# Early-fusion attention on one core: one key tile for two chunks of queries as the unit of the attention loop

## Chip, cores and metric

One core of a Trainium2 (trn2) chip. The metric is the device time of one execution in microseconds. The kernel before takes 7927.04 us, the median of 3 runs (7918.55 to 7933.26).

## The reference, cut to what matters

```python
h = concat([x @ W_tok + pe, txt], axis=1)          # 8 batches, N = 1152 tokens, C = 128
h = h + attn(layernorm(h)); h = h + ffn(layernorm(h))

def attn(x, w_qkv, w_proj, b_proj, R):             # 8 heads, Dh = 16
    q, k, v = ...
    diff = q[:, :, :, None, :] - k[:, :, None, :, :]
    score = prod(sin(R * diff) / diff, axis=-1)    # R where diff is near 0
    a4 = score ** 4
    attn = a4 / (sum(a4, axis=-1) + 1e-6)
    out = attn @ v
    return out @ w_proj.T + b_proj
```

## The kernel before

Three parts follow one another: tokens, Q/K/V and the powers and sines of each head (`tokens_and_qkv`), the attention (`fast_attention`, L552; `general_attention` is skipped for these inputs) and projection, mixing and feed-forward (`project_and_ffn`). The change is in the attention alone.

**Scores.** For each of 64 heads (8 batches x 8) the 1152 x 1152 scores are products over 16 dimensions. Eight pairs of dimensions are each a matmul of trigonometric features (108 rows deep, f16): `wk` is the stationary side, `wq` the moving one. A ninth factor is an exponential, whose exponent is three f16 matmuls deep (`ex`, 98 rows). So a tile of 128 keys x 384 queries is eight fills of PSUM, one exponent, seven multiplications, and two squarings. Its weights then multiply V (17 columns, the 17th of ones, fp32) and are summed over the 9 key tiles in PSUM (`av_ps`); the sums, `s_out`, are divided later.

**Units and turns.** The queries are in 3 chunks of 384 (`QC`). A unit is two tiles, index k = 0, 1, side by side in PSUM and SBUF (768 columns). A turn of the loop (`step(j, ...)`, w = 0 to 26) does two heads, 2j and 2j+1, in 27 units; the first turn is written out (`step(0, True)`), 31 more are in a hardware loop on each engine. `tile_of` (L535) numbers the 54 tiles in one row: head, chunk, key tile. So a unit's two tiles are mostly neighbouring key tiles of the same chunk; k=0 is summed in the partitions 0 to 16 of `av_ps` and k=1 in 32 to 48 (`LANES`). Each chunk has 9 tiles, an odd number, so both column groups hold a part of its sum, and every other chunk ends in the middle of a unit.

**The engines' order in unit w of turn j** (u = 27j + w), each engine's instructions in the order of the program:
- TensorE (`step`, L802): the exponent of the next unit (`exponent_fill`), fills 0 and 1 of the chain, the weighing of unit w-2 (`weigh`), fill of pair 0 of the next unit, chain fill 2, half of a projection job, chain fill 3, the fill of the last pair of the next unit, chain fill 4, the other half of the job, chain fill 5. Two units of a turn first wait in `head_ready` (L791) for the features, V and exponents of the next head: w=12 (`SECOND` - 1) and w=26.
- ScalarE (L919): `exponent_ahead` (exp, PSUM to SBUF), `read_sums` of w-3, `split_high`, `first_ahead`, `read_sums` of w-2, `square` of w-1, `last_ahead`, `exponent_job`, `square_again`.
- VectorE (L985): six multiplications of PSUM with SBUF, c = 0 to 5 (L997), alternating between `prod` and `expo`; after them the job's rest (L958) and `split_rest` (L966).
- GpSimd (L1047): `complete` of w-1 (L1039: `prod` times `expo`), `multiply` (L1022), `join` of w+1 (L1033: `expo` times `last`), `even` (L1027).
- SyncE (`body`, L682): all loads and stores, in nine steps (`tile`) of three units each.

**Projection jobs.** The exponents of a head come from six jobs (2 sides x 3 chunks): two fp32 matmuls of TensorE (`exponent_part`, L735; each shows as two in the trace) into `feat_ps`, ScalarE's and VectorE's copies into `ex`. `JOBS` (L529) puts them in w=1, 3, ..., 11 for head 2j+1 and w=15, 17, ..., 25 for head 2j+2. The first needs GpSimd's `even` of its side (`EVENS`: w=0, 5, 14, 19) and this the loads of the powers (`load_pows`).

**Features.** In each three units GpSimd multiplies one tile of sines (`multiply`, w%3=0), ScalarE rounds it to f16 (`split_high`, w%3=1), VectorE keeps the rest (`split_rest`, w%3=2), SyncE stores both (`store_feat`) and loads the next. `load_head` (L640) brings a finished head back as `wq` and `wk` (six loads of 648 KB); it waits until the last fill that uses the old head is done.

**Sums.** When a chunk's ninth tile is weighed, ScalarE copies the lower column group to `sums` (L906), VectorE adds the upper one (`add_sums`, L983) and signals `read_out`; TensorE's first weighing of the next chunk waits for it (L780):

```python
if tile == 0 and not (type(j) is int and j == 0 and w == 0):
    pe.wait_ge(read_out, 2 * NQ * j + (UT * w + k) // KT)
nc.tensor.matmul(av_ps[LANES * k:LANES * k + VW, 0:QC], vv[:, par, tile, :], pow4[:, w % RING, k, :],
                 start=(tile < 2), stop=(tile >= KT - 2)).then_inc(weighed, 1)
```

A chunk's last weighing stands in the units w=6, 10, 15, 19, 24 and 28 (w=1 of the next turn). Where it ends on k=0, the weighing with k=1 is moved behind chain fill 4 (`edge`, L806); where it ends on k=1, the wait stands in the next unit.

## Time and profile before

| what | value |
|---|---|
| runs | 7918.55, 7927.04, 7933.26 us |
| the profiled execution, its time | 7921.47 us |
| its span (first to last instruction) | 7919.6 us |
| busy in the span: TensorE (PE) | 5790.8 us, 73% |
| VectorE (DVE) | 5958.7 us, 75% |
| ScalarE (ACT) | 4419.4 us, 56% |
| GpSimd (POOL) | 4701.5 us, 59% |
| DMA | 1140 MB, mean 144 GB/s |
| granted clock of TensorE, mean | 0.856 |

The stages by the first and last chain multiplication of VectorE: before the loop 0 to 1054.7 us, the attention loop 1054.7 to 7273.8, the rest to 7919.6. Busy shares are means over these stages. A wait in brackets is idle time of that engine just before the instruction, with what released it. A matmul's record holds its time in the pipeline, so the records overlap; a few of them are missing.

### The profile page before, as it was taken

To read this page: it belongs to the slowest core of one execution; us is meant where nothing else is said; L and a number is where in the kernel's file an instruction comes from. 1 tells how busy PE (TensorE), PEld (TensorE's weight loads), DVE (VectorE), ACT (ScalarE), POOL (GpSimd) and SP (SyncE) were. 2 spreads that over 40 slices of the span, in tenths; PEclk is the share of its full clock that TensorE was granted. 3 is DMA by queue.
4 is the path that set the end of the run, shared out by engine and by line. 5 is a ranking of instruction groups with operands and counts; after the bars stand their busy time and mean duration, and the time that the engine had idled before them with its cause. 6 is when DMAs were issued, how large, how long until landed. Compare 5 with 4: busy or idle time off the path is not lost. (4 is left out here: it accounts for less than half of the span.)

```text
span 7919.6 us, 101917 instructions
## 1 busy us (share of the span) xinstructions
PE 5790.8 (73%) x25869; PEld 2389.4 (30%) x25869; DVE 5958.7 (75%) x6615; ACT 4419.4 (56%) x5646; POOL 4701.5 (59%) x2208
## 2 busy tenths in 40 slices
PE   1111058888888888888888888888888888887777
PEld 1110023333333333333333333333333333332455
DVE  4334158888888888888888888888888888887444
ACT  3324046666666666666666666666666666664111
POOL 1112147777777777777777777777777777775000
PEclk6555579899999999999999999999999999998676
DMA  6677644444445454455444444454454545444010
GB/s 151 170 178 191 187 153 147 147 148 149 149 150 155 150 156 151 150 151 155 150 147 150 151 148 149 149 154 149 150 151 149 152 151 155 149 150 147 19 28 21
DMA packets 303552, 1140.03 MB, mean 144 GB/s; under 512 B 36909, under 2 KB 67860, under 8 KB 288468
## 3 DMA queue, kind: packets, MB, share of 16 engines
q1 hardware_dynamic: 302932, 1132.57, 48.3%
q8 instruction: 290, 4.75, 0.3%
q14 instruction: 330, 2.70, 0.1%
HBM read 796.23 MB, written 343.39 MB: 144 GB/s over the span
## 5 line engine op out<-in xcount | busy, mean ns | idle before, releaser
L763 PE MATMUL f_slots<-f_wq,f_wk 108*128 108x384 f16 x13828 | 3215.3, 347 | 443.1 <-DVE f_expo L997 207.4
L997 DVE SCALAR_TENSOR_TENSOR f_prod<-f_slots,f_prod 128x768 f32<-128x768 f32 x2592 | 2461.9, 950 | 639.8 <-PE f_slots L763 605.8
L997 DVE SCALAR_TENSOR_TENSOR f_expo<-f_slots,f_expo 128x768 f32<-128x768 f32 x2592 | 2453.5, 947 | 248.7 <-PE f_slots L763 245.3
L1033 POOL TENSOR_TENSOR f_expo<-f_expo,f_last 128x768 f32<-128x768 f32 x865 | 1573.3, 1819 | 1654.7 <-ACT f_last L883 1654.6
L763 PEld LDWEIGHTS f_slots<-f_wq,f_wk 108*128 108x128 f16 x13828 | 1110.1, 101 | 2749.2 <-DVE f_expo L997 866.0
L1039 POOL TENSOR_TENSOR f_prod<-f_prod,f_expo 128x768 f32<-128x768 f32 x864 | 1836.3, 2125 | 50.7 <-DVE f_expo L997 50.5
L754 PE MATMUL f_slots<-f_ex 98*128 98x384 f16 x5190 | 1057.7, 342 | 337.2 <-DVE f_ex L958 115.9
L876 ACT ACTIVATE f_prod<-f_slots 128x768 f32<-128x768 f32 x865 | 701.7, 811 | 936.9 <-PE f_slots L763 929.8
L781 PE MATMUL f_av_ps<-f_pow,f_vv 128*17 128x384 f32 x3456 | 887.3, 538 | 280.0 <-DVE f_sums L983 274.5
L869 ACT ACTIVATE f_expo<-f_slots 128x768 f32<-128x768 f32 x865 | 701.9, 811 | 695.4 <-PE f_slots L754 690.1
L890 ACT ACTIVATE f_pow<-f_prod,f_r 128x768 f32<-128x768 f32 x864 | 804.3, 931 | 413.7 <-POOL f_prod L1039 403.2
L1022 POOL TENSOR_TENSOR f_uu<-f_uu,f_vb 128x1152 f32<-128x1152 f32 x297 | 781.8, 2632 | 75.1 <-DMA f_vb<-s_ktrig 52.7
L754 PEld LDWEIGHTS f_slots<-f_ex 98*128 98x128 f16 x5190 | 506.6, 101 | 766.7 <-issue 309.0
L894 ACT ACTIVATE f_pow<-f_pow 128x768 f32<-128x768 f32 x864 | 723.1, 837 | 0.0
L883 ACT ACTIVATE f_last<-f_slots 128x768 f32<-128x768 f32 x865 | 694.7, 803 | 49.5 <-PE f_slots L763 37.9
L966 DVE SCALAR_TENSOR_TENSOR f_part<-f_uu,f_part 128x1152 f16<-128x1152 f32 x297 | 454.7, 1531 | 75.3 <-ACT f_part L862 75.3
L1027 POOL TENSOR_TENSOR f_evn<-f_evn,f_odd 128x1152 f32<-128x1152 f32 x130 | 418.1, 3216 | 143.6 <-DMA f_evn<-s_qpows 118.2
L743 PE MATMUL f_feat_ps<-f_odd,f_project 128*98 128x384 f32 x780 | 344.1, 524 | 216.8 <-POOL f_evn L1027 211.4
L243 PE MATMUL a_tok_ps<-a_wtok,a_xT 29*128 29x128 f32 x128 | 30.2, 426 | 580.3 <-DMA a_xT<-in_xT 580.3
L437 POOL TENSOR_TENSOR a_pows<-a_pows,a_p 128x1152 f32<-128x1152 f32 x16 | 47.7, 2983 | 646.2 <-ACT a_p L388 620.8
L862 ACT ACTIVATE f_part<-f_uu 128x1152 f16<-128x1152 f32 x297 | 343.0, 1155 | 76.5 <-POOL f_uu L1022 76.5
L853 ACT ACTIVATE f_ex<-f_feat_ps,f_lift 98x384 f16<-98x384 f32 x390 | 226.5, 581 | 268.8 <-PE f_feat_ps L743 266.9
(132 smaller groups left out, 3224.4 us busy)
## 6 DMA issues: line engine op xcount, KB each, us to landing
f_wq<-s_feat SPq DMA_DIRECT2D x195, 648.0 KB
f_wk<-s_feat SPq DMA_DIRECT2D x195, 648.0 KB
s_feat<-f_part SPq DMA_DIRECT2D x396, 288.0 KB, 2.8
f_uu<-s_qtrig SPq DMA_DIRECT2D x301, 216.0 KB
f_vb<-s_qtrig SPq DMA_DIRECT2D x301, 216.0 KB
f_uu<-s_ktrig SPq DMA_DIRECT2D x297, 216.0 KB
f_vb<-s_ktrig SPq DMA_DIRECT2D x297, 216.0 KB
f_odd<-s_qpows SPq DMA_DIRECT2D x66, 576.0 KB
```

What stands on the lines that cost most here:

```text
L754: mm = nc.tensor.matmul(slots[:, AHEAD_SLOT, k, 0:QC], ex[:, par, 1, b, kt], ex[:, par, 0, a, q], start=(n == 0), stop=(n == 2))
L763: mm = nc.tensor.matmul(slots[:, slot, k, 0:QC], wk[:, par, pair, kt], wq[:, par, pair, q], start=True, stop=True)
L781: nc.tensor.matmul(av_ps[LANES * k:LANES * k + VW, 0:QC], vv[:, par, tile, :], pow4[:, w % RING, k, :], start=(tile < 2), stop=(tile >= KT ...
L869: nc.scalar.activation(expo[:, w % RING], slots[:, AHEAD_SLOT, :, 0:QC], ACT.Exp, scale=0.25 / LSCALE ** 2).then_inc(exped, 1)
L876: nc.scalar.activation(prod[:, w % RING], slots[:, AHEAD_SLOT, :, 0:QC], ACT.Copy, scale=GNORM).then_inc(first_copied, 1)
L883: nc.scalar.activation(last[:], slots[:, AHEAD_SLOT, :, 0:QC], ACT.Copy, scale=GNORM).then_inc(last_copied, 1)
L890: nc.scalar.activation(pow4[:, w % RING], prod[:, w % RING], ACT.Square, scale=r_[:, 3:4]).then_inc(squared, 1)
L894: nc.scalar.activation(pow4[:, w % RING], pow4[:, w % RING], ACT.Square).then_inc(squared, 1)
L997: nc.vector.scalar_tensor_tensor(limb, slots[:, CHAIN_SLOTS[c % 2], :, 0:QC], GNORM, limb, ALU.mult, ALU.mult).then_inc(chained, 1)
L1022: nc.gpsimd.tensor_tensor(uu[:, slot, :], uu[:, slot, :], vb[:, slot, :], ALU.mult).then_inc(multiplied, 1)
L1033: nc.gpsimd.tensor_tensor(expo[:, w % RING], expo[:, w % RING], last[:], ALU.mult).then_inc(joined, 1)
L1039: nc.gpsimd.tensor_tensor(prod[:, w % RING], prod[:, w % RING], expo[:, w % RING], ALU.mult).then_inc(completed, 1)
```

## The change

1. `tile_of(w, k)`: a unit is one key tile (w % 9) for two chunks, 2(w//9) and 2(w//9)+1. So a turn has three groups of nine units instead of six runs of nine tiles. In the middle group the two chunks belong to different heads.
2. Each chunk is summed in one column group, from tile 0 to tile 8. `read_sums` is two copies of ScalarE, at w=1 (for the turn before), 10 and 19, between `exponent_ahead` and `first_ahead`; `add_sums` is gone. The stores of the sums go in three pairs.
3. The second head is needed from unit 9: `SECOND` is 9 and `head_ready` stands at w=8 and w=26. The first head is free after unit 17 (`FREE` = 18).
4. `JOBS` and `EVENS` move to the places in the diff; the first job and the first `even` of an odd head are done in the turn before (in the first turn: ahead of the loop).
5. On ScalarE `split_high` goes behind `first_ahead`, and `last_ahead` ahead of `square`. On VectorE `split_rest` goes from w%3=2 to w%3=1.
6. On SyncE `load_pows`, `load_v`, `load_head` and `out_group` move between the steps.

```diff
-SECOND = UNITS // 2
+SECOND = KT
+FREE = 2 * KT
-JOBS = {1: (0, 0), 3: (0, 1), 5: (0, 2), 7: (1, 0), 9: (1, 1), 11: (1, 2)}
-EVENS = {0: 0, 5: 1}
-def tile_of(g):
-
-    return g // HT % 2, g % HT // KT, g % KT
+JOBS = {17: (2, 0, 0), 18: (2, 0, 1), 20: (2, 0, 2), 21: (2, 1, 0), 23: (2, 1, 1), 24: (2, 1, 2),
+        26: (3, 0, 0), 0: (1, 0, 1), 2: (1, 0, 2), 3: (1, 1, 0), 5: (1, 1, 1), 6: (1, 1, 2)}
+EVENS = {2: (1, 1), 15: (2, 0), 19: (2, 1), 24: (3, 0)}
+ROUNDS = (2, 1)
+def tile_of(w, k):
+
+    chunk = 2 * (w // KT) + k
+    return chunk // NQ, chunk % NQ, w % KT
...
-                            sp.wait_ge(chain_filled, MULS * (STEP * (m - 1) + (STEP if par else SECOND + 1)))
+                            sp.wait_ge(chain_filled, MULS * (STEP * (m - 1) + (STEP if par else FREE)))
...
-                            sp.wait_ge(weighed, HT * (h - 1))
+                            sp.wait_ge(weighed, UT * (STEP * (m - 1) + (STEP if par else FREE)))
...
                             if tile == 0:
-                                if not first:
-                                    out_group(j - 1, 4)
-                                load_pows(2 * j + 1, 1)
                                 load_head(2 * j + 1, j, 1)
                             if tile == 1:
                                 if not first:
-                                    out_group(j - 1, 5)
+                                    out_group(j - 1, 2)
                                 load_v(2 * j + 1, j, 1)
                             if tile == 2:
                                 load_pows(2 * j + 2, 0)
                             if tile == 3:
+                                load_pows(2 * j + 2, 1)
+                            if tile == 4:
                                 out_group(j, 0)
-                            if tile == 4:
+                            if tile == 6:
+                                load_head(2 * j + 2, j + 1, 0)
+                            if tile == 7:
                                 out_group(j, 1)
-                                load_pows(2 * j + 2, 1)
-                            if tile == 6:
-                                out_group(j, 2)
-                                load_head(2 * j + 2, j + 1, 0)
                                 load_v(2 * j + 2, j + 1, 0)
-                            if tile == 7:
-                                out_group(j, 3)
                                 load_pows(2 * j + 3, 0)
-
+                            if tile == 8:
+                                load_pows(2 * j + 3, 1)
...
-                    def weigh(j, w, k):
-
-                        g = (UT * w + k) % (2 * HT)
-                        par, _, tile = tile_of(g)
-                        if k == 0:
-                            pe.wait_ge(squared, 2 * (STEP * j + w + 1))
-                        if tile == 0 and not (type(j) is int and j == 0 and w == 0):
-                            pe.wait_ge(read_out, 2 * NQ * j + (UT * w + k) // KT)
-                        nc.tensor.matmul(av_ps[LANES * k:LANES * k + VW, 0:QC], vv[:, par, tile, :], pow4[:, w % RING, k, :],
-                                         start=(tile < 2), stop=(tile >= KT - 2)).then_inc(weighed, 1)
+                    def weigh(j, w):
+
+                        pe.wait_ge(squared, 2 * (STEP * j + w + 1))
+                        if w % KT == 0 and not (type(j) is int and j == 0 and w == 0):
+                            pe.wait_ge(read_out, UT * (NQ * j + w // KT))
+                        for k in range(UT):
+                            par, _, tile = tile_of(w % STEP, k)
+                            nc.tensor.matmul(av_ps[LANES * k:LANES * k + VW, 0:QC], vv[:, par, tile, :], pow4[:, w % RING, k, :],
+                                             start=(tile == 0), stop=(tile == KT - 1)).then_inc(weighed, 1)
...
+                        for k in range(UT):
+                            nc.scalar.activation(sums[LANES * k:LANES * k + VW, ring, :], av_ps[LANES * k:LANES * k + VW, 0:QC],
+                                                 ACT.Copy).then_inc(read_out, 1)
...
                             exponent_ahead(u + 1, w + 1)
-                            if not (first and w < 3):
-                                read_sums(j, w - 3, 1)
+                            if (w - 2) % KT == KT - 1 and not (first and w < 2):
+                                read_sums(*((j, w - 2) if w > 1 else (j - 1, STEP + w - 2)))
+                            first_ahead(u + 1, w + 1)
                             if w % EVERY == 1:
                                 split_high(j + 1, w // EVERY)
-                            first_ahead(u + 1, w + 1)
-                            if not (first and w < 2):
-                                read_sums(j, w - 2, 0)
+                            last_ahead(u + 1)
                             if not (first and w == 0):
                                 square(u - 1, w - 1)
-                            last_ahead(u + 1)
...
-                                if c == 5 and w % EVERY == 2:
+                                if c == 5 and w % EVERY == 1:
                                     split_rest(j + 1, w // EVERY)
...
+                            if w in EVENS:
+                                ahead, side = EVENS[w]
+                                even(2 * j + ahead, side)
```

## Rows read from the trace of the kernel before

**Rows 1.** Stages (start:end us, length, busy by engine, clock, DMA share, GB/s).

```profile
1054.70:1264.30 209.60, 167.23 (x750) 62.61 (x748) 166.09 (x188) 123.87 (x160) 139.76 (x67) 0.88 0.48 148
1264.30:7273.80 6009.50, 5011.20 (x23240) 1921.97 (x23238) 5177.58 (x5860) 3893.88 (x5021) 4376.38 (x2077) 0.93 0.49 150
```

**Rows 2.** One turn by units: w=0, 8, 9, 10, 11 and 26; columns as before.

```profile
3011.37:3017.89 6.52, 5.81 (x27) 1.84 (x26) 5.38 (x7) 3.65 (x6) 3.23 (x2) 0.85 0.34 128
...
3067.85:3074.62 6.77, 6.14 (x33) 2.01 (x32) 6.77 (x9) 4.16 (x6) 4.70 (x3) 1.00 0.34 130
3074.62:3080.33 5.71, 4.95 (x26) 2.37 (x24) 5.71 (x8) 4.36 (x6) 5.71 (x3) 1.00 0.50 159
3080.33:3085.76 5.43, 4.82 (x26) 1.70 (x26) 5.26 (x7) 4.84 (x7) 3.62 (x3) 1.00 0.37 149
3085.76:3097.44 11.68, 7.71 (x32) 3.18 (x31) 7.81 (x10) 4.93 (x8) 5.87 (x4) 0.85 0.08 31
...
3195.11:3206.40 11.29, 7.21 (x27) 2.28 (x26) 7.00 (x7) 3.81 (x6) 6.08 (x3) 0.80 0.19 66
```

**Rows 3.** Timeline in w=11 and the start of w=12 (start us, us).

```profile
3088.22 1.34 PE L781 MATMUL f_av_ps<-f_pow,f_vv 128*17 128x384 f32 x4 [2.07 <-DVE f_sums L983]
...
3090.99 0.96 DVE L997 SCALAR_TENSOR_TENSOR f_prod<-f_slots,f_prod 128x768 f32<-128x768 f32 x1 [2.83 <-PE f_slots L763]
...
3095.58 1.35 DVE L966 SCALAR_TENSOR_TENSOR f_part<-f_uu,f_part 128x1152 f16<-128x1152 f32 x1
...
3095.94 1.14 PE L754 MATMUL f_slots<-f_ex 98*128 98x384 f16 x6 [1.90 <-DVE f_ex L958]
```

**Rows 4.** Timeline from w=26 over the turn of the loop into w=1.

```profile
3204.01 1.71 PE L754 MATMUL f_slots<-f_ex 98*128 98x384 f16 x6 [3.46 <-issue]
...
3206.40 0.96 DVE L997 SCALAR_TENSOR_TENSOR f_prod<-f_slots,f_prod 128x768 f32<-128x768 f32 x1 [3.05 <-PE f_slots L763]
...
3215.70 0.89 PE L743 MATMUL f_feat_ps<-f_odd,f_project 128*98 128x384 f32 x2 [1.09 <-POOL f_evn L1027]
...
3216.95 0.96 DVE L997 SCALAR_TENSOR_TENSOR f_expo<-f_slots,f_expo 128x768 f32<-128x768 f32 x1 [1.35 <-PE f_slots L763]
```

**Rows 5.** Timeline of w=8, a unit with a split.

```profile
3067.89 0.83 PE L781 MATMUL f_av_ps<-f_pow,f_vv 128*17 128x384 f32 x4
...
3069.19 0.81 ACT L876 ACTIVATE f_prod<-f_slots 128x768 f32<-128x768 f32 x1 [1.05 <-PE f_slots L763]
...
3070.72 0.80 ACT L883 ACTIVATE f_last<-f_slots 128x768 f32<-128x768 f32 x1
...
3071.66 1.82 POOL L1033 TENSOR_TENSOR f_expo<-f_expo,f_last 128x768 f32<-128x768 f32 x1 [2.07 <-ACT f_last L883]
...
3073.04 1.66 DVE L966 SCALAR_TENSOR_TENSOR f_part<-f_uu,f_part 128x1152 f16<-128x1152 f32 x1
...
3073.44 2.93 POOL L1039 TENSOR_TENSOR f_prod<-f_prod,f_expo 128x768 f32<-128x768 f32 x1
```

**Rows 6.** Groups in the loop (count, busy us, mean ns, idle before).

```profile
L1022 POOL TENSOR_TENSOR f_uu<-f_uu,f_vb 128x1152 f32<-128x1152 f32 x279 | 734.6, 2633 | 0.0
...
L1027 POOL TENSOR_TENSOR f_evn<-f_evn,f_odd 128x1152 f32<-128x1152 f32 x124 | 399.9, 3225 | 0.0
...
L862 ACT ACTIVATE f_part<-f_uu 128x1152 f16<-128x1152 f32 x279 | 322.3, 1155 | 0.0
...
L906 ACT ACTIVATE f_sums<-f_av_ps 17x384 f32<-17x384 f32 x186 | 86.2, 464 | 0.0
```

**Rows 7.** DMA issues in that turn (count, KB each, median us to landing).

```profile
f_vv<-s_v SPq DMA_DIRECT2D x2, 76.5 KB, 18.6
```

**Rows 8.** Timeline from the first head's loads into the first turn.

```profile
1009.14 1.64 SPq L652 DMA_DIRECT2D f_wq<-s_feat  x3
...
1045.41 2.10 PE L754 MATMUL f_slots<-f_ex 98*128 98x384 f16 x6 [98.44 <-DMA f_wk<-s_feat]
...
1078.47 1.57 PE L743 MATMUL f_feat_ps<-f_odd,f_project 128*98 128x384 f32 x2 [16.52 <-POOL f_evn L1027]
```

More of the change, by code:

```diff
@@ L789, in _ @@
                                 exponent_part(0, side, i, k)
+                    for k in range(2):
+                        exponent_part(1, 0, 0, k)
                     def head_ready(h, m, par):
@@ L797, in job_part @@
                     def job_part(j, w, k):
-                        for o, side, i in jobs_beside(w):
-                            exponent_part(2 * j + 1 + o, side, i, k)
+                        if w in JOBS:
+                            ahead, side, i = JOBS[w]
+                            exponent_part(2 * j + ahead, side, i, k)
                     def step(j, first):
@@ L842, in _ @@
                     for w in (-2, -1):
-                        for k in range(UT):
-                            weigh(BH // 2, w, k)
+                        weigh(BH // 2, w)
             @block.scalar
@@ L998, in step @@
                                                                limb, ALU.mult, ALU.mult).then_inc(chained, 1)
[L999 to L1006 removed]
+                                if c == 5 and w in JOBS:
+                                    ahead, side, i = JOBS[w]
+                                    exponent_job(2 * j + ahead, ahead % 2, side, i)
+                                if c == 5 and w % EVERY == 1:
                                     split_rest(j + 1, w // EVERY)
[L1009 removed]
+                    step(0)
                     with dve.Fori(1, BH // 2) as j:
[L1011 to L1012 removed]
+                        step(j)
             @block.gpsimd
@@ L1044, in _ @@
                         multiply(0, tile)
+                    even(1, 0)
                     join(0, 0)
@@ L1053, in step @@
                             join(STEP * j + w + 1, w + 1)
-                            for o, side in evens_beside(w):
-                                even(2 * j + 1 + o, side)
+                            if w in EVENS:
+                                ahead, side = EVENS[w]
+                                even(2 * j + ahead, side)
                     step(0, True)
```

81 lines of the change are left out of this document (26 added, 55 removed).

## The prediction, before the change was run

> **What bounds the kernel now.** I read the stages first [rows 1], then one turn of the attention loop unit by unit [rows 2], then timelines inside single units. After its first turn the loop takes 31 more and 6009.5 of the span's 7919.6 us, 193.85 us a turn; no engine is busy in all of it (VectorE 5177.6, TensorE 5011.2, GpSimd 4376.4 us) [rows 1]. Inside one turn the units differ widely [rows 2]. A plain unit lasts 5.43: six products of VectorE issued 0.865 us apart (5.2) and one fill of TensorE. A unit with a projection job (w=9) lasts 5.71, one with a split (w=8) 6.77. But w=11 lasts 11.68 and w=26 11.29. So VectorE is the pace where nothing waits, and about 30 us a turn are waits at fixed places. They are:
> - Six ends of a chunk. At w=11 TensorE stands in front of its weighing until VectorE has added the two halves, and VectorE then waits 2.83 us for a fill queued behind the weighing [rows 3]. The granted clock of that unit is 0.85, against 1.00 in the plain one [rows 2]: part of it ran at the 1.2 GHz level instead of 2.4 GHz after the wait. The other five ends, w=2, 6, 15, 20 and 24, repeat this.
> - Two waits for a job of the unit before: TensorE waits 1.90 us for VectorE's job before the next exponents [rows 3] (w=11 to 12; w=25 to 26 alike).
> - The turn of the loop: 3.46 us without anything on TensorE, VectorE idle 3.05 us [rows 4].
> - A job that waits for GpSimd's `even` of the unit before: TensorE 1.09, VectorE 1.35 us [rows 4]; a similar one in w=15.
>
> **The sum of a turn after the change.** Chain, fills, exponents and weighings keep their number and shapes: 27 plain units, 27 x 5.43 = 146.6 us.
> - Twelve jobs at 5.71 - 5.43 = 0.28 each [rows 2]: 3.4. None shares a unit with a split any more. Six pairs stand in adjacent units; TensorE is busy 4.82 us in a plain unit already [rows 2] and a job adds four fp32 matmuls, so I put 0.15 on each pair (half a job's 0.28): 0.9.
> - Nine splits. Before, the price of one is 6.77 - 5.43 = 1.34 [rows 2]. Three instructions move. ScalarE's `split_high` (1.16 us [rows 6]) stood ahead of `first_ahead`, in a hole of 1.05 us where ScalarE waits for TensorE [rows 5]; now it stands behind it and ahead of `last_ahead`. Reckoned from the first product of w=8 (3067.85), `first_ahead` ends at 2.15, `split_high` would at 3.3 and `last_ahead` at 4.1 instead of 3.67 (it was behind a square), and where a unit follows a plain one, 0.25 later. I take 0.5 us late; GpSimd's join then ends at 6.1 instead of 5.63. VectorE's split wants to start at 5.2. The split that meets the end of a join there lasts 1.66 us and ends 1.22 us after the join's end (3074.70 against 3073.48) [rows 5]. So its end shifts with the join's, and the unit lasts 7.27 instead of 6.77. Price 1.84 x 9 = 16.6. Bounds: 1.34 (the join is as early as before) to 2.5 (`split_high`'s whole 1.16 lands in it). I take 1.84, the end being tied to the join's in the nearest row.
> - A completion of GpSimd that meets the split lasts 2.93 us [rows 5], as long as a join (1.82) and 1.1 more. It now comes in a step without a multiply (the split is in w%3=1, the multiply in w%3=0), where GpSimd has 1.8 us to spare. Zero, hidden by that; without the cover 1.1 each.
> - Ends of chunks: all six go, with VectorE's six additions. In their place three pairs of ScalarE copies (0.46 each [rows 6]), at w=1, 10, 19. TensorE's weighing ends 0.87 us into the unit (3067.89 + 0.83 - 3067.85) [rows 5]; the pair takes 0.93 from there, and `first_ahead`, which started at 1.34, starts at 1.8: 0.5 us late. Queued behind the copies: `first_ahead`, `split_high`, `last_ahead`, and so TensorE's last fill and the join. The next weighing waits for `read_out` a unit later, when it is long there. 3 x 0.5 = 1.5; bounds 0 and 3 x 0.93 = 2.8.
> - `last_ahead` changes places with `square`, which waits for GpSimd's completion. In w=8 `last_ahead` came right behind the square (3070.72) [rows 5], so it can come some tenths earlier, but a plain unit gains little: TensorE's fills hold it at 5.43 (last fill of the unit, six exponent matmuls, first fill of the next). The two squares end 0.8 us later; TensorE's weighing two units on asks for them, with about that much to spare. Zero; bounds minus 0.2 and plus 0.2 in each unit, 5 us a turn either way, the largest bound of the sum.
> - The two waits for a job go: jobs end at w=6 and w=24, the heads are asked for at w=8 and w=26.
> - The turn of the loop stays. Beyond a plain unit w=26 holds 5.86 us [rows 2], of which 1.2 is a fill at the slow clock after the job wait that goes; w=0 holds 1.09. I keep 5.6 for both. The split that was hidden in this hole has moved out, which the nine above include.
> - The four `even`s (3.23 us in the mean, where some meet a split; a multiply of the same shape 2.63, and I take that [rows 6]). Those at w=15, 19 and 24 stand next to a split unit and two steps ahead of their jobs; the split gives GpSimd time, taken as zero. The one at w=2 starts after join, at 5.5, ends at 8.1, and the job in w=3 needs it: 0.85 by the 1.35 of rows 4, less 0.5 since no multiply stands ahead. Behind it GpSimd has a completion, a multiply (2.63) and the join that VectorE's second product of w=4 needs: 1.2 more. 2.05 in all; bounds 0 and 3.3.
>
> Together 146.6 + 3.4 + 0.9 + 16.6 + 1.5 + 5.6 + 2.05 = 176.65 us a turn, 17.2 less than 193.85; 31 turns give 533 us.
>
> The queues of SyncE: the same bytes a turn. The heads' six loads were issued at w=1 and w=19, and wanted at 12 and 26; now they are issued at about w=0 and w=18 and wanted at 8 and 26, that is within 50 to 54 us. The small load of V, issued behind them, lands after 18.6 us [rows 7]; in the crowded prologue the head's last load was there 36.3 us after the first was issued (1045.41 - 1009.14) [rows 8]. So they are hidden with 14 us or more to spare. The powers for head 2j+3 are issued near w=21 and wanted in w=24, some 20 us later; behind a head load in the queue that is the tightest; a few us late would hold GpSimd, not VectorE at once. Zero.
>
> The start: job and `even` of head 1 now stand ahead of the first unit. TensorE's job waited for that `even` 16.52 us inside unit 1, until 1078.47 [rows 8]. The exponents of unit 0, at 1045.41 before, now come at about 1081.7: 36.3 us later, while the first turn, 209.6 [rows 1], falls to 176.65: 32.95 less. Costs 3.4. The tail after 7273.8 isn't touched.
>
> The profiled execution took 7921.5 us, 5.6 below the median of the runs. 7921.5 - 533.2 + 3.4 = 7391.7, and 5.6 for the median: 7397, minus 6.7%.
>
> **A rule against the change.** The rows first: a split is 1.35 us with no join beside it [rows 3] and 1.66 with one, and the completion behind it grows to 2.93 [rows 5]. The Trainium skill, SBUF — State Buffer, "SBUF: two separate sides", says that VectorE with two SBUF inputs and GpSimd take a shared port pair as an exclusive lock: "the other fully blocks". By that rule the moved split pays the whole lateness of the join; by the 1.34 of a split unit alone, without the rule, the sum would be 172.15 us a turn. By that rule the split would end 1.35 us after the join; the trace agrees within 0.13 us (1.22).
>
> **Rivals.**
> - *A, the split doesn't pay for the later join.* It is so if `last_ahead` isn't late (its fill comes late anyway) or the products of VectorE shift too. For: before the change such lateness cost nothing in w%3=1. Against: the 1.22 above. 4.5 us a turn less: 7397 - 4.5 x 32 = 7253.
> - *B, GpSimd becomes the bound where the waits covered it.* Its work is 27 x 1.82 + 18 x 1.82 + 9 x 2.93 + 9 x 2.63 + 4 x 2.63 = 142.5 us of 177 [rows 5, 6], and in w%3=0 a completion, a multiply and a join take 6.3 of the 6.3 us that VectorE leaves. If the three other `even`s cost 2 us each: 182.65, and 7397 + 6 x 32 = 7589.
> - *C, the heads or V come too late, slower than before.* Place: w=8 and w=26, TensorE ahead of the exponents. It decides from a landing 50 us after issue; with 9 us too late at both, that is a landing after 59 us, the turn is 176.65 + 18 = 194.65 and the kernel 7397 + 18 x 32 = 7973. For: the engines of the DMA are busy already for half of the loop (0.49) [rows 1]. Against: 36.3 us in the worst stretch seen.
> - *D, the ends of chunks don't vanish:* the copies of ScalarE come as late as the addition did, 2.5 us at three places instead of 0.5. 7397 + 6 x 32 = 7589. Against: the weighing that waits is a unit later.
>
> **How the numbers follow.** Forecast 0.60 (with each turn 4 us off either way, less than if all bounds fell to one side, 7270 to 7525); A 0.18; B 0.13; C 0.05, of it 0.02 slower than before; D 0.04. The range takes in A's 7253 and B's and D's 7589, each with some us for the same bounds: 7225 to 7610. 0.2% of the time is about what a measurement can tell from no change. All but C's tail is faster: 0.97, within 0.2% 0.01, slower 0.02.
>
> **What would show it.** In the profile after: a turn of 177 us; no VectorE addition; units 10 and 11 near 7.8 and 5.5; split units 7.3 with a split of 2.0 to 2.3 us behind a join; w=3 and 4 longer by 2; TensorE's granted clock in the loop above 0.93; TensorE waiting on a DMA nowhere. Wrong: split units of 6.8 (A), GpSimd without idle time and VectorE waiting for joins (B), a wait of TensorE on DMA at w=8 or 26 (C).

## The result, and the profile after

The changed kernel took 7822.1 us (7805 to 7829, 4 runs) beside 7926.5 for the kernel before; the ratio is 0.9866, 95% interval 0.9847 to 0.9884. It is faster by 1.3%, where 6.7% were predicted, and lies outside the range (7225 to 7610). A turn of the loop takes 190.2 us by the second row below (5895.6 / 31), 13.5 more than the 176.65 of the sum. (The unit tables further down are means over turns 1 to 30, by which it is 190.3, and 194.0 before.) The stages first, with the columns of [rows 1]: first turn of the loop, then the 31 others.

```profile
1089.00:1270.40 181.40, 157.20 (x746) 60.88 (x746) 168.01 (x184) 121.53 (x159) 136.99 (x67) 0.94 0.50 147
1270.40:7166.00 5895.60, 4901.26 (x23243) 1919.13 (x23244) 5239.98 (x5673) 3854.28 (x5022) 4335.11 (x2077) 0.93 0.51 153
```

The start cost no more than the sum has: the loop begins at 1089.0 (1091.0 predicted). The granted clock in the loop is 0.93, as before: part of the promised gain never came. Six units of one turn, w=10, 11, 13, 16, 26 and 0 of the next, same columns [rows 2]:

```profile
3054.07:3062.04 7.97, 6.56 (x34) 2.10 (x33) 7.58 (x8) 6.46 (x9) 5.31 (x4) 1.00 0.58 164
3062.04:3069.03 6.99, 5.22 (x19) 2.17 (x20) 5.36 (x7) 3.92 (x5) 5.06 (x3) 0.76 0.48 183
3074.71:3081.98 7.27, 6.77 (x34) 1.93 (x32) 7.15 (x7) 5.49 (x8) 4.88 (x4) 1.00 0.07 26
3093.08:3100.93 7.85, 6.60 (x34) 1.93 (x32) 7.74 (x8) 5.60 (x7) 7.85 (x5) 1.00 0.17 65
3159.03:3171.95 12.92, 9.93 (x34) 3.85 (x34) 6.17 (x8) 5.05 (x7) 9.72 (x5) 0.74 0.43 161
3171.95:3184.36 12.41, 7.12 (x28) 3.49 (x26) 6.10 (x8) 4.49 (x7) 1.91 (x2) 0.72 0.70 169
```

These units are of three kinds. w=10 and w=13 are what the sum says (7.77 and 7.27). w=11, a plain unit, should be 5.43 and ran at a granted clock of 0.76. (w=16 has two lengths, told apart further down.) And w=26 and w=0, 9.9 and 6.5 us in the sum (its 5.6 for the turn of the loop shared out, their jobs not counted), take 12.9 and 12.4. In w=26 and w=0 the timeline has this (start us, us, then what ended the idle time before):

```profile
3164.90 1.82 POOL L1004 TENSOR_TENSOR f_expo<-f_expo,f_last 128x768 f32<-128x768 f32 x1 [2.34 <-ACT f_last L869]
...
3165.95 0.84 ACT L880 ACTIVATE f_pow<-f_pow 128x768 f32<-128x768 f32 x1
...
3167.89 1.93 PE L744 MATMUL f_slots<-f_ex 98*128 98x384 f16 x6 [2.24 <-issue]
...
3171.95 0.96 DVE L973 SCALAR_TENSOR_TENSOR f_prod<-f_slots,f_prod 128x768 f32<-128x768 f32 x1 [4.78 <-PE f_slots L753]
...
3176.49 0.81 ACT L855 ACTIVATE f_expo<-f_slots 128x768 f32<-128x768 f32 x1 [9.71 <-issue]
...
3177.36 1.46 PE L753 MATMUL f_slots<-f_wq,f_wk 108*128 108x384 f16 x4 [5.29 <-ACT f_expo L855]
...
3178.86 0.96 DVE L973 SCALAR_TENSOR_TENSOR f_prod<-f_slots,f_prod 128x768 f32<-128x768 f32 x1 [5.08 <-PE f_slots L753]
...
3182.45 1.82 POOL L1004 TENSOR_TENSOR f_expo<-f_expo,f_last 128x768 f32<-128x768 f32 x1 [11.36 <-ACT f_last L869]
```

ScalarE ends its last work of the turn at 3166.79 and issues nothing for 9.71 us, although TensorE's exponents, which L855 copies, were there from about 3170. Nothing that the profile shows ended that wait ("issue"). Behind it stand TensorE for 5.29 us, VectorE for 5.08 and GpSimd for 11.36. Before, this place had one hole, of TensorE, 3.46 us [rows 4], and ScalarE's wait there ended with TensorE's exponents. The waits over the loop (total us, times, longest) show that it comes in every turn:

```profile
ACT f_expo L855 <- issue: 285.9, 30, 12.3
...
PE f_slots L753 <- ACT f_expo L855: 139.2, 30, 7.0
...
ACT f_pow L876 <- POOL f_prod L1010: 107.6, 93, 4.5
...
PE f_slots L744 <- issue: 97.8, 30, 6.3
DVE f_prod L973 <- issue: 78.8, 15, 5.6
```

The last two rows matter too. TensorE has a wait of its own at the turn, as before the change (99.9 us in 30 waits there), and in 15 turns VectorE's wait behind w=26 also ended with nothing that the profile shows; before the change all 30 of these ended with TensorE's fill.

The groups of the whole execution that answer to [rows 5, 6] (count, busy us, mean ns, idle before): completion, split and `even`.

```profile
L1010 POOL TENSOR_TENSOR f_prod<-f_prod,f_expo 128x768 f32<-128x768 f32 x864 | 1814.2, 2100 | 17.1 <-DVE f_expo L973 16.8
...
L951 DVE SCALAR_TENSOR_TENSOR f_part<-f_uu,f_part 128x1152 f16<-128x1152 f32 x297 | 655.2, 2206 | 71.5 <-ACT f_part L848 71.5
...
L998 POOL TENSOR_TENSOR f_evn<-f_evn,f_odd 128x1152 f32<-128x1152 f32 x131 | 381.0, 2909 | 208.8 <-DMA f_evn<-s_qpows 184.6
```

### The profile page after: what moved, and what is told of

Read it like the earlier page. It is cut to its first block and busy times, and to the rows that moved or that the text cites. A ratio compares the mean times of both kernels' runs of the same rounds, so it can differ in the third digit from the quotient of the medians.

```text
span 7822.8 us, 101117 instructions
## 1 busy us (share of the span) xinstructions
PE 5686.3 (73%) x25873; PEld 2393.6 (31%) x25873; DVE 6022.1 (77%) x6424; ACT 4378.3 (56%) x5647; POOL 4659.6 (60%) x2209
## 5 line engine op out<-in xcount | busy, mean ns | idle before, releaser
L753 PE MATMUL f_slots<-f_wq,f_wk 108*128 108x384 f16 x13828 | 3163.6, 342 | 724.1 <-DVE f_prod L973 253.3
L1004 POOL TENSOR_TENSOR f_expo<-f_expo,f_last 128x768 f32<-128x768 f32 x865 | 1598.0, 1847 | 1560.8 <-ACT f_last L869 1560.8
L1010 POOL TENSOR_TENSOR f_prod<-f_prod,f_expo 128x768 f32<-128x768 f32 x864 | 1814.2, 2100 | 17.1 <-DVE f_expo L973 16.8
L855 ACT ACTIVATE f_expo<-f_slots 128x768 f32<-128x768 f32 x865 | 692.6, 801 | 353.6 <-issue 285.9
L770 PE MATMUL f_av_ps<-f_pow,f_vv 128*17 128x384 f32 x3456 | 761.3, 520 | 113.2 <-ACT f_pow L880 112.5
L951 DVE SCALAR_TENSOR_TENSOR f_part<-f_uu,f_part 128x1152 f16<-128x1152 f32 x297 | 655.2, 2206 | 71.5 <-ACT f_part L848 71.5
L998 POOL TENSOR_TENSOR f_evn<-f_evn,f_odd 128x1152 f32<-128x1152 f32 x131 | 381.0, 2909 | 208.8 <-DMA f_evn<-s_qpows 184.6
L733 PE MATMUL f_feat_ps<-f_evn,f_project 128*98 128x384 f32 x782 | 341.3, 519 | 0.0
```

Of the source, the lines that this page charges most:

```text
L733: mm = nc.tensor.matmul(feat_ps[0:LROWS, 0:QC], project[:, side, k, :], pows[:, side, i * QC:(i + 1) * QC], start=(k == 0), stop=(k == 1))
L753: mm = nc.tensor.matmul(slots[:, slot, k, 0:QC], wk[:, par, pair, kt], wq[:, par, pair, q], start=True, stop=True)
L1004: nc.gpsimd.tensor_tensor(expo[:, w % RING], expo[:, w % RING], last[:], ALU.mult).then_inc(joined, 1)
L1010: nc.gpsimd.tensor_tensor(prod[:, w % RING], prod[:, w % RING], expo[:, w % RING], ALU.mult).then_inc(completed, 1)
```

## The theories

**F:** at the turn of the loop ScalarE waits for its own instructions to be brought in, twice in a row where the kernel before had one such wait under TensorE's. Whether it does depends on where the loop stands in ScalarE's code, which the change moved by some instructions. **G:** the hole comes from the new order of the work, and code has no part in it. **Port:** the split, now at the end of a unit in which GpSimd runs join and completion without a pause, loses their shared access to memory more often than the sum has. **Clock:** TensorE, after its pause near a split, runs the next unit in part at the half clock (1.2 instead of 2.4 GHz). **Powers:** the powers for the `even` of w=24 come late.

## Experiments

All times are medians; the ratio is to the kernel before on the same chip, with its 95% interval. The experiments ran on four chips, on which the kernel before took 7920 to 7934 us, so differences between experiments of some 10 us say nothing. e5, e6, e8, e9 and all that build on them contain e1's 16 instructions.

### e1, e2: sixteen small instructions ahead of ScalarE's loop

```diff
+        pad = sb("f_pad", [P, 16])
...
                     act.wait_ge(scaled, SCALED)
+                    for i in range(16):
+                        nc.scalar.activation(pad[:, i:i + 1], r_[:, 0:1], ACT.Copy)
```

They run once, ahead of the loop, and nobody reads them. e1 is the changed kernel with them, e2 the kernel before with them.

> The kernel after with 16 one-column copies of ScalarE ahead of the attention loop, so that the code of its loop lies 16 instructions further on; nothing in the loop differs. Theory F (at the turn of the loop ScalarE waits twice in a row for its own code, 4.8 us ahead of its first instruction and 4.8 us again two instructions later, because of where a boundary of its code lies): one of the two waits goes, ScalarE's idle time put down to issue in the loop falls from 285.9 to some 60 to 150 us, unit w=0 falls from 12.4 to about 7, and the kernel to 7822 - 31 x 5 = about 7670 us. Theory G (the loads that now run at the turn delay it): nothing moves, 7822 within 0.3%.

> The kernel before with the same 16 copies. Under F the time can move either way by up to 5 us a turn, since before the change ScalarE had one such wait of 5.9 us, hidden behind the one of TensorE (3.7 us and the exponents): from 7926 to at most 8080, or nothing. Under G nothing moves. The 16 copies themselves are ahead of the loop, where ScalarE is idle: 0.

e1: 7620.7 us, 0.9617 (0.9595 to 0.9638); e2: 7914.6, 0.9989 (0.9974 to 1.0004). Sixteen instructions that do nothing make the changed kernel 201 us faster (F had about 150), and the kernel before no different. The timeline of e1 at the same place:

```profile
3103.45 1.37 PE L745 MATMUL f_slots<-f_ex 98*128 98x384 f16 x6 [3.21 <-issue]
...
3104.95 0.81 ACT L856 ACTIVATE f_expo<-f_slots 128x768 f32<-128x768 f32 x1 [3.34 <-PE f_slots L745]
...
3106.86 0.96 DVE L976 SCALAR_TENSOR_TENSOR f_prod<-f_slots,f_prod 128x768 f32<-128x768 f32 x1 [5.03 <-PE f_slots L754]
3107.44 0.93 PE L754 MATMUL f_slots<-f_wq,f_wk 108*128 108x384 f16 x4
```

ScalarE now waits for TensorE and for no issue, and TensorE's fill follows 0.58 us behind VectorE's product instead of 5.41. w=0 falls from 12.14 to 6.46 us in the mean. w=26 gives some of it back: it grows from 12.71 to 13.87, while GpSimd's `even` waits longer for its powers (35.2 us over the loop in the changed kernel, 59.7 in e1). The queues that bring instructions are seen too. The DMA of about one such place, 25 us of the changed kernel (3160 to 3185), then 18 us of e1 (3096 to 3114); queue: packets, MB, share of 16 engines:

```profile
...
q14 instruction: 5, 0.04, 0.6%
q8 instruction: 2, 0.03, 0.5%
```

```profile
...
q8 instruction: 2, 0.03, 0.7%
q14 instruction: 2, 0.02, 0.2%
```

### e4, e7: 64 and 128 of them

The same edit with 64 and with 128 instead of 16. If code is brought in by pieces, the effect must come back with the length of a piece.

> The kernel after with 64 such copies instead of 16. Under F the same as with 16 if no other boundary comes to lie near the loop's first or last instructions: about 7670. Under G 7822.

> The kernel after with 128 copies instead of 16. If ScalarE's code is fetched in pieces of 128 instructions, a boundary lies again where it lay without copies: both waits are back, w=0 is 12.4 us and the kernel 7822. If the pieces are of 256 or the boundary isn't what matters: about 7620 to 7660.

e4: 7640.7, 0.9644 (0.9612 to 0.9677). e7: 7802.8, 0.9861 (0.9827 to 0.9894), that is the changed kernel again. The wait of ScalarE for issue in e4, then in e7:

```profile
ACT f_expo L856 <- issue: 96.8, 20, 5.6
```

```profile
ACT f_expo L856 <- issue: 286.3, 30, 11.3
```

So the time goes with where the loop stands in ScalarE's code, and not with more instructions, time or memory ahead of the loop: 0 and 128 are bad, 16 and 64 good. If it repeats at all, four points are what a period of 128 instructions would give. The number of packets alone doesn't decide: the loop of e4 has 311 of q14 like the changed kernel, the kernel before 310, and e2 461 without being slower. That what counts is whether the second round falls where ScalarE is needed fits this, but no run tests it by itself. The Trainium skill, Advanced Engine Details and Errata, "ISA Cache", gives a line of 16 KB for 256 instructions, two lines in all. That a line is lost and fetched again fits; the packets seen here on q14 are half that long, and half its 256 instructions bring the effect back; here the measurement decides.

### e3: split_high ahead of first_ahead

The changed kernel with ScalarE's `split_high` back in its old place, but in the three units where the copies of the sums stand.

```diff
+                            if w % EVERY == 1 and w not in (1, 10, 19):
+                                split_high(j + 1, w // EVERY)
                             first_ahead(u + 1, w + 1)
-                            if w % EVERY == 1:
+                            if w in (1, 10, 19):
                                 split_high(j + 1, w // EVERY)
```

> The kernel after with split_high ahead of first_ahead again in the six split units without a reading of sums (w=4, 7, 13, 16, 22, 25); in w=1, 10, 19 it stays behind. Theory L (the split of VectorE waits for the end of GpSimd's join, and that is later because of split_high): the six splits shorten from 2.2 us in the mean to about 1.7, each such unit by 0.3 to 0.5 us: 6 x 0.4 x 32 = 77 us, to about 7745. Rival (the split's length is set by other GpSimd work, the even's and completions): split units stay at 7.04 to 7.3, 7822 within 0.3%. The code of ScalarE keeps its length, so the turn stays as it is.

7786.1, 0.9821 (0.9799 to 0.9844), 36 us less than the changed kernel, where 77 were expected. In the split units w=4, 7 and 22 nothing moved by over 0.12 us in the mean, w=13 fell by 0.35 (7.28 to 6.93), w=16 by 0.47 and w=25 by 0.55, while w=26 grew by 1.7. The join of w=7 starts 4.03 us into the unit, and 4.09 without the edit: the last fill of TensorE sets it, not `split_high`. So its lateness is no price of 0.5 us in each of them; it costs at w=13 and where GpSimd is full.

### e5, e6: the powers earlier, the `even` of slot 2 a unit earlier

Both on e1.

```diff
+                            if tile == 7:
+                                load_pows(2 * j + 3, 0)
                             load_uv(*((j + 1, tile + 2) if tile + 2 < TILES else (j + 2, tile + 2 - TILES)))
...
                                 load_v(2 * j + 2, j + 1, 0)
-                                load_pows(2 * j + 3, 0)
```

```diff
-EVENS = {2: (1, 1), 15: (2, 0), 19: (2, 1), 24: (3, 0)}
+EVENS = {1: (1, 1), 15: (2, 0), 19: (2, 1), 24: (3, 0)}
```

> The kernel with 16 copies (7621 us), and load_pows(2j+3, 0) ahead of load_uv in SyncE's step 7 instead of behind load_v. Theory P (the even of w=24 waits about 2 us a turn for its powers, 59.7 us in 29 turns; behind it the completion and the join of w=25 are late, and VectorE and TensorE wait in w=26): GpSimd's wait for DMA goes, w=26 falls from 13.8 by 1 to 3 us, the kernel by 31 x 1 to 3 us, to 7530 to 7590. Rival (w=26 is long by the turn of the loop alone): 7621 within 0.3%.

> The kernel with 16 copies, and the even of side 1 of the odd head in w=1, beside a split unit and two units ahead of its job, instead of w=2. If that even is what lengthens w=3 (6.94 for 5.71) and w=4 (7.69 for 7.05), both fall and 1.9 us a turn go: 7621 - 60 = 7560. If GpSimd's work only piles up elsewhere (w=2 or 4): 7621 within 0.3%.

e5: 7611.7, 0.9612 (0.9589 to 0.9635), 9 us under e1 by its median and not told apart from it, where 30 to 90 were expected. Its w=26 fell by 2.5 us (13.87 to 11.35), all of it in the six products (8.36 to 5.82 from the first's start to the last's end), and its w=25 grew by 1.3. Two turns of e5 show why, at w=25. GpSimd has the same timetable in both; the split doesn't:

```profile
3274.28 1.84 POOL L1008 TENSOR_TENSOR f_expo<-f_expo,f_last 128x768 f32<-128x768 f32 x1
...
3274.87 4.23 DVE L955 SCALAR_TENSOR_TENSOR f_part<-f_uu,f_part 128x1152 f16<-128x1152 f32 x1
...
3276.05 1.83 POOL L1014 TENSOR_TENSOR f_prod<-f_prod,f_expo 128x768 f32<-128x768 f32 x1
```

```profile
3093.27 1.80 POOL L1008 TENSOR_TENSOR f_expo<-f_expo,f_last 128x768 f32<-128x768 f32 x1
...
3093.84 2.45 DVE L955 SCALAR_TENSOR_TENSOR f_part<-f_uu,f_part 128x1152 f16<-128x1152 f32 x1
...
3095.04 2.92 POOL L1014 TENSOR_TENSOR f_prod<-f_prod,f_expo 128x768 f32<-128x768 f32 x1
```

Where join and completion follow each other without a gap, either the completion waits for the split (2.45 and 2.92) or the split for both (4.23 and 1.83). e6: 7566.7, 0.9558 (0.9533 to 0.9584), 54 us under e1: w=3 and w=4 together fall by 1.6 us and w=2 grows by 0.6. w=26, not touched, fell by 1.4 as well.

### e8: TensorE kept busy

On e1, one matmul whose result nobody reads, at the end of each split unit and in the unit after it.

```diff
+                            if w % EVERY == 2:
+                                keep_clock()
                             pe.wait_ge(exped, u + 2)
...
                             chain_fill(j, w, 5)
+                            if w % EVERY == 1:
+                                keep_clock()
```

> The kernel with 16 copies, and one fp32 matmul of constants more (17 columns of the stationary side, 384 moving, two records of 0.4 us) into an unused part of PSUM at the end of each split unit and behind the weighing of the unit after it. Theory C (TensorE's clock falls to the 1.2 GHz level after the idle time of a split unit, and that makes w=8 6.3, w=11 6.3 and w=12 6.2 instead of 5.43 to 5.66): the clock stays at the 2.4 GHz level there and 2.5 us a turn go: 7621 - 78 = 7543. If the added work costs more than it saves, TensorE being in the way of the next fill: 7621 to 7700.

7582.0, 0.9561 (0.9536 to 0.9586): 39 us less than e1, with more work (78 were expected). w=8, 9, 11, 12 and 14 fall to 5.43, 5.66, 5.70, 5.82 and 5.43 us, from 6.29, 5.98, 6.22, 6.16 and 5.77 in e1; w=0, 4, 16 and 17 grow by 0.3 to 0.55. In the changed kernel itself the pause and its price stand in w=10 and w=11:

```profile
3059.08 1.82 POOL L1004 TENSOR_TENSOR f_expo<-f_expo,f_last 128x768 f32<-128x768 f32 x1 [2.66 <-ACT f_last L869]
...
3059.84 2.27 DVE L951 SCALAR_TENSOR_TENSOR f_part<-f_uu,f_part 128x1152 f16<-128x1152 f32 x1
...
3060.86 2.93 POOL L1010 TENSOR_TENSOR f_prod<-f_prod,f_expo 128x768 f32<-128x768 f32 x1
...
3063.04 0.50 PE L753 MATMUL f_slots<-f_wq,f_wk 108*128 108x384 f16 x2 [1.01 <-DVE f_prod L973]
...
3066.23 2.13 PE L744 MATMUL f_slots<-f_ex 98*128 98x384 f16 x6
```

The six exponent matmuls take 2.13 us, 1.14 in the plain unit (3091.57 in the same trace): the 1.2 GHz level after the pause behind the split.

The pause alone does not decide it. w=11 has two lengths, 5.43 and 7.01 us, and TensorE's pause ahead of it is 1.02 us in both. In the changed kernel 27 of 30 turns have the long one, in e1 15, in e8 5, with a pause of 0.98. So the slow clock lengthens these units, and the added matmuls make it rarer; so did the 16 instructions of ScalarE, which change nothing in w=10 or w=11. What tips it in a given turn stays open. The matmuls also change TensorE's code: its waits by "issue" at the turn fall from 101.1 us over the loop to 62.2. The units named above lie away from the turn.

At w=16 and w=17 the trace of the changed kernel shows the same without an experiment. Two turns, w=16 and then w=17 of each, the columns of [rows 2]:

```profile
3856.17:3865.77 9.60, 6.84 (x34) 1.93 (x32) 9.48 (x7) 6.41 (x8) 8.46 (x5) 1.00 0.13 54
3865.77:3872.99 7.22, 6.22 (x24) 3.07 (x24) 5.99 (x9) 3.37 (x5) 2.18 (x2) 0.76 0.44 156
4047.30:4055.15 7.85, 6.61 (x34) 1.93 (x32) 7.73 (x8) 5.60 (x7) 7.85 (x5) 1.00 0.14 57
4055.15:4060.86 5.71, 4.95 (x26) 2.36 (x24) 5.71 (x8) 3.69 (x6) 3.67 (x3) 1.00 0.45 159
```

In 13 of the 30 turns the split of w=16 loses the port twice and the unit takes 9.6 us. TensorE then pauses 2.51 us, for 0.76 in the other turn shown, and in these 13 turns and no others w=17 takes 7.2 instead of 5.71, at a granted clock of 0.76.

### e9, e10, e12: the split in the middle of a unit

VectorE's split behind the third product of the unit after; e9 on e1, e10 with the edits of e5 and e6 too, e12 on the kernel before (within the unit in which the split stood).

```diff
-                                if c == 5 and w % EVERY == 1:
+                                if c == 2 and w % EVERY == 2:
                                     split_rest(j + 1, w // EVERY)
```

> The changed kernel with the 16 small ScalarE instructions ahead of the loop (7621 us), and VectorE's split of the next weights moved from the end of the unit w % 3 == 1 to behind the third multiply of the unit after it. Theory (port): at the end of a unit GpSimd runs completion and join without a pause, and the split is held up by them (2.2 us in the mean, 3.3 at w=16, for 1.54 in the kernel before). In the middle of a unit GpSimd is idle, so the split should take 1.35 to 1.6 us and no more, the split units should fall from 7.0-8.0 to 5.5-6.0, the units after them gain about 1.2, and the two-valued w=16 should be gone. A turn is 4.5 to 7 us shorter: 7400 to 7480 us. Rival (the split only moves): VectorE's pause in the middle of the unit is passed on to the last multiply, the join and the next unit in full; then 7621 within 0.3%.

> The kernel of the run e9_split_mid with two more moves: the even weights of slot 2 made in w=1 and not in w=2, and the first powers of the turn after next loaded ahead of the rows of tile 7. Alone, the first was worth 54 us (7621 to 7567) and the second 9 us. If the gains add up: the time of e9_split_mid less 50 to 100 us, 7330 to 7420 by the first theory, 7525 to 7570 by the rival. A fourth turn in which the split still loses the port beside two completions in w=25 would take back 1.3 us a turn, 40 us.

> The kernel before, with nothing but the split moved on VectorE from the end of the unit w % 3 == 2 to behind the third multiply of that unit. There the join does not stand beside the split, and the split has 1.54 us. Theory (port): about 0.2 us of the split and what it took from the completion are saved nine times a turn, 7870 to 7926 us. Rival: the units in which it stood are bounded by it alone, so that it saves its whole share: 7500 to 7700 us; or VectorE's pause in the middle of the unit delays the last multiply, and it is slower, 7926 to 8000 us.

e9: 7749.4, 0.9798 (0.9771 to 0.9824). e10: 7634.4, 0.9631 (0.9600 to 0.9663). e12: 8043.2, 1.0151 (1.0122 to 1.0180). The split has its 1.35 us in the mean of eight units of e9 and 1.45 at w=20, so it no longer loses the port. But the time isn't saved: all three are slower than the theory and its rivals have them, and e9 is 129 us slower than e1. The units 1 to 25 together gain only 1.9 us a turn, and w=26 goes from 13.87 to 19.26: GpSimd's `even` waits 5.02 us there for its powers, since in SyncE's queue their load stands behind the store of the result of the split at w=20, which ends 4.2 us into w=20 (3100.37) and no longer at its start (3120.23 in the changed kernel, w=20 from 3120.15).

```profile
3039.79 1.35 DVE L954 SCALAR_TENSOR_TENSOR f_part<-f_uu,f_part 128x1152 f16<-128x1152 f32 x1
...
3042.06 0.69 PE L754 MATMUL f_slots<-f_wq,f_wk 108*128 108x384 f16 x2 [1.63 <-DVE f_expo L976]
...
3042.54 2.13 PE L745 MATMUL f_slots<-f_ex 98*128 98x384 f16 x6
...
3133.49 2.62 POOL L1001 TENSOR_TENSOR f_evn<-f_evn,f_odd 128x1152 f32<-128x1152 f32 x1 [5.02 <-DMA f_evn<-s_qpows]
```

The first three rows are w=11 of e9: TensorE stands for 1.63 us while VectorE splits, and runs the exponents at the half clock again.

### e11, e13, e14: what adds up

e11 is e6 with the matmuls of e8. e13 is e10 with two such matmuls in the middle of the split's unit:

```diff
+                            if w % EVERY == 2:
+                                keep_clock()
+                                keep_clock()
                             chain_fill(j, w, 4)
```

e14 is e11 with the edits of e5 and e3.

> The changed kernel with the 16 small instructions, the even weights of slot 2 in w=1, and one idle matmul in each split unit and in the unit after it (its result is read by nobody). Alone the two were worth 54 us and 39 us on 7621. If they are two causes: 7525 to 7545 us. If both act through the same pause of TensorE: no lower than 7560.

> The kernel of the run e10_split_mid_even_1_pows_early (7634 us) with two idle matmuls on TensorE in the pause that the moved split makes in the middle of a unit (their result is read by nobody). In that run the split has its 1.35 us, but TensorE stands for 1.6 us in its unit and then runs the exponents at the half clock (2.13 us for six, 1.14 at the full clock). Theory (clock): this is what the moved split pays for; without it units 8, 9, 11, 14 and 17 fall by 0.6 to 1.5 us, 3 to 7 us a turn: 7400 to 7540 us. Rival (the pause itself, passed down the chain, is the whole price): 7634 within 0.5%.

> The kernel of the run e11_even_1_busy_pe (7525 us) with the first powers of the turn after next loaded ahead of the rows of tile 7 (9 us when alone) and ScalarE's split_high ahead of first_ahead in six of the nine split units (36 us when alone on the changed kernel, of which the profile showed 0.35 us a turn at w=13). If the late powers are what is left of w=26: w=26 falls from 12.4 to about 10 us, and the time to 7440 to 7500 us, unless the split of w=25 is held up once more (plus 1.3 us a turn). If they are not: 7525 within 0.3%.

e11: 7525.1, 0.9514 (0.9487 to 0.9541): the two gains add up (54 and 39 us alone, 96 together). e13: 7523.6, 0.9477 (0.9460 to 0.9494), 111 us under e10. The exponents of its w=11 (row one) are back at 1.14 us, and the mean of w=11 is 6.96 instead of 7.60. That is 0.6 of the 2.2 us that it has over a plain unit; the rest goes with the pause. And with the clock back, the moved split is about as fast as the one at the unit's end: 7524 us here, 7525 in e11, which lacks e5's edit.

```profile
2977.32 1.14 PE L746 MATMUL f_slots<-f_ex 98*128 98x384 f16 x6
```

e13 also bears on the hole at the turn of the loop. Its loop has 6 packets of q8 where e10 has 277, and TensorE waits nowhere by "issue" (132.8 us in e10). Yet the hole from the last product of w=26 to the first of w=0 is 5.22 us (6.03 in e10). In all 30 turns it is now VectorE's own wait that ends with nothing shown:

```profile
DVE f_prod L984 <- issue: 140.8, 30, 5.3
```

e14: 7477.6, 0.9430 (0.9401 to 0.9459), the fastest of the study. w=26 falls from 12.39 to 11.16 us, half of what the theory has for it: its six products now take 5.77 us, and what is left is the hole behind them, 5.39. w=25 grows from 7.62 to 8.65, the split beside two operations of GpSimd.

## Why the prediction was wrong

Predicted and measured us of a turn: w=0 6.5 and 12.1; w=26 9.9 and 12.7; w=1 to 25 together 160.2 and 165.5. (The jobs of w=0 and w=26 are counted with w=1 to 25.) The profiled execution took 433 us more than forecast. The 31 turns are 419 of it and the first turn 5 (181.4 for 176.65); the start came 2 better, and the tail took 656.8 us for 645.8, 11 more. No edit touches the tail, and it takes 641 to 664 us in the profiled executions of this study.

- **Ends of chunks: right.** No addition is left on VectorE, and w=2, 6, 11, 15, 20 and 24 fell from 9.65, 8.61, 11.52, 9.63, 9.70 and 7.95 to 5.87, 5.80, 6.86, 5.66, 6.35 and 5.77 us in the mean. The units with copies are 7.82, 7.97 and 7.73 (7.77 in the sum).
- **Split units: mostly right in size, not in their reason.** 7.11, 7.28 and 7.04 at w=7, 13 and 22 stand beside the 7.27, with a split of 1.93 to 1.95 us (2.27 where the copies stand). The split ends 1.21 us behind the join in w=10 (3062.11 against 3060.90). By the exclusive lock that the Trainium skill names (SBUF — State Buffer, "SBUF: two separate sides") it would be 1.35, the split's time alone; the trace agrees within 0.14. But the join isn't late by `split_high` (e3): at w=7 it ends 5.90 us into the unit, for 6.1 in the sum and 5.63 before. And I had GpSimd's timetable in one case only: at w=16 and w=25 an `even` stands ahead, and completion, join and completion follow without a gap. There the split takes 3.3 and 2.7 us, and the units 8.61 and 7.77. "Those at w=15, 19 and 24 ... the split gives GpSimd time, taken as zero" is a step that failed; about 1.8 us a turn.
- **The turn of the loop: the step that failed.** "The turn of the loop stays. ... I keep 5.6 for both." (Its own terms, 5.86 + 1.09 - 1.2, give 5.75.) In w=0 it costs 5.6 us more. I took the hole as a property of the kernel's work, and ScalarE's part of it goes with where the loop stands in its code. With 16 instructions ahead of it the same kernel takes 7621 us; 201 of the 425 us missed are this. Even so 7621 lies 11 us outside the range, and 224 us are missed by other steps. The rows of before showed a hole of TensorE for "issue". ScalarE's 4.92 us of idle time there ended with TensorE, and a wait of its own under it would not have shown; two packets of q14 start around it (3202.0 and 3204.8). Where the pieces would fall after the change no row could tell, but a bound of one more such hole, some 5 us a turn, belonged in the range.
- **w=26: 2.8 us too short.** Two parts of it, over 30 turns. From the last product of w=26 to the first of w=0 it is 5.77 us; before it was 4.54, with a split inside. The variants of the changed kernel have 5.2 to 6.0 there, so taking the split out made no room. In part of the turns VectorE's own wait ends it (15 of 30 here, none before, all in e13): so TensorE's wait and VectorE's stand side by side, and removing one leaves the other. Why either is longer than the 4.54 stays open. And the six products take 6.95 us, for 5.3 in the sum. I took out the 1.2 us of slow clock together with the wait for the job, and in its place came a new wait: the `even` of w=24 starts late for its powers (2.24 us at 3153.50), the completion behind it is late, ScalarE's square waits for that, and TensorE stands in front of its weighing:

```profile
3153.50 2.63 POOL L998 TENSOR_TENSOR f_evn<-f_evn,f_odd 128x1152 f32<-128x1152 f32 x1 [2.24 <-DMA f_evn<-s_qpows]
...
3156.16 2.95 DVE L951 SCALAR_TENSOR_TENSOR f_part<-f_uu,f_part 128x1152 f16<-128x1152 f32 x1
...
3157.92 0.94 ACT L876 ACTIVATE f_pow<-f_prod,f_r 128x768 f32<-128x768 f32 x1 [3.01 <-POOL f_prod L1010]
...
3159.79 0.83 PE L770 MATMUL f_av_ps<-f_pow,f_vv 128*17 128x384 f32 x4 [2.94 <-ACT f_pow L880]
```

The prediction named the powers as "the tightest" and priced them at zero, since GpSimd's lateness would not hold VectorE at once. It held TensorE instead, by the square: with the powers early (e5, e14) the products are back at 5.82 and 5.77. In e5 little came of it for the whole, since w=25 grew by 1.3 and w=8, 9 and 14 by 0.3 to 0.4 each.
- **The clock: not in the sum.** I had the granted clock rise above 0.93; it stayed there. The pauses of TensorE at the ends of chunks went, and those behind the splits came. 1.4 us at w=11 and 1.3 at w=12, both plain units, and 0.6 at w=17. Of the 2.7 at w=11 and w=12 e1 gives 1.2 back, for a reason not shown, and the matmuls of e8 another 0.9.
- **The `even` of w=2: right.** w=3 and w=4 take 6.96 and 7.82 us, 14.8 together; the sum, with the split and the job in them, has 15.0.
- **Heads and V, the start: right.** TensorE waits for V once in the whole loop, 2.0 us, and for no head. The start came 2 us better than reckoned.
- **Rivals.** A's premise holds, TensorE's fill and not `split_high` sets `last_ahead`, and yet the split units are not 6.8: the split ends 1.2 us behind a join that ends 0.3 us later than before. B's mechanism shows at w=16 and w=25 alone, GpSimd being idle else. C and D didn't come. None of them, nor the range, had the loop's turn in it.

Together: 5.6 for w=0, 2.8 for w=26, 2.7 for the clock at w=11 and 12, 1.8 at w=16 and 25, 0.6 for the clock at w=17 and 0.6 at w=20, make 14.1 where 13.7 us a turn were missed; some tenths went the other way elsewhere. For w=0 the cause was taken away and the time came back (e1). For w=26 that holds for its products (e5, e14) but not for the kernel's time, and not for the hole. At w=11, 12 and 17 the slow clock is read from the trace; e8 makes it rarer at w=11 and 12, but what brings it on is not shown. For w=16 and 25 the exclusive lock is read from the trace too; e9, which takes it away, brings another pause. What lengthens w=20, at a granted clock of 0.99 in the mean, stays open, and why e6 shortens w=26 too.

## What to carry to other kernels

A long unrolled loop can have waits for code at its turn, on more than one engine, and a change of an engine's instructions can move them, here by 2.5% of the time: before judging a change by 1 to 3%, run it with a few idle instructions ahead of the loop, and look for an engine whose wait ends by "issue". When an operation is moved, price it by what its new neighbours on the shared port do around it, both where it wins and where it loses, and not by its own mean. And where TensorE pauses near a unit's end, price what it runs next at both clocks, since the same 1.02 us pause had both behind it: a pause that goes at one place and comes at another may give nothing back.

## What the runs showed of the hardware

- ScalarE's place in its code is worth 201 us of 7822 in 31 turns: 7822 and 7803 us with 0 and 128 instructions ahead of the loop, 7621 and 7641 with 16 and 64.
- A split of VectorE beside back-to-back operations of GpSimd takes 2.45 or 4.23 us with the same timetable of GpSimd, and 1.35 alone.
- More matmuls made a kernel faster: 39 us (e8 against e1) and 111 us (e13 against e10). The granted clock went from 0.872 to 0.880 and from 0.865 to 0.886 over the span; TensorE's own waits at the turn also fell, to 62.2 us and to none.
- A unit of VectorE's plain 5.43 us takes 7.01 at the slow clock. The same 1.02 us pause of TensorE ahead of it was followed by either, 27 to 3 in the changed kernel and 15 to 15 in e1.
- Two engines can have their own wait at a loop's turn at once: with TensorE's gone (e13), VectorE's 4.7 us remained.
